# A long fused kernel: weight copies cut in pieces, opening tables on GpSimd, half of the opening's tiles turned by DMA, a later router in linear attention

**Profiler page.** One profiled execution on the slowest core, in us unless ns is written; L12 is line 12 of the kernel. 1 busy time (PEld: TensorE's weight loads), 2 busy tenths in 40 slices (PEclk: granted clock), 3 DMA queues, 4 the chain that ended last, 5 costly groups with the idle time before them and its releaser, 6 DMA issues.

```text
span 2797.1 us, 66120 instructions; the slowest of 8 cores (2781.3 to 2797.1 us)
## 1 busy us (share of the span) xinstructions
PE 2670.6 (95%) x24146; PEld 1431.2 (51%) x24514; DVE 980.9 (35%) x1804; ACT 1633.9 (58%) x1928; POOL 1022.4 (37%) x1120
## 2 busy tenths in 40 slices
PE   4998999999999997999999999999999999999999
PEld 3665666566666654444444444544444444444444
DVE  6222234322222232232222213778777622222221
ACT  5898999999999997132333322566555533223332
POOL 5554455544444450231243303333334432232221
PEclk9999999999999999999999999999999999999999
DMA  6244435523123356974566215344436672564220
GB/s 157 39 82 66 76 77 114 101 76 74 36 68 79 89 114 125 250 157 98 113 136 136 76 49 153 104 113 126 110 91 144 123 171 76 118 129 106 80 74 31
DMA packets 292246, 289.39 MB, mean 103 GB/s; under 512 B 207776, under 2 KB 228320, under 8 KB 291808
## 3 DMA queue, kind: packets, MB, share of 16 engines
q1 hardware_dynamic: 265360, 224.01, 30.6%
q0 software_dynamic: 26576, 61.14, 14.6%
HBM read 216.12 MB, written 71.30 MB: 103 GB/s over the span
## 4 chain that ended last, share of the span: by engine, by line
PE 87%; DVE 4%; issue 4%; ACT 2%; DMA 2%; SPq 1%; POOL 1%; DVEq 0%; ACTq 0%; POOLq 0%
PE wide L1204 16%; PE wide L1182 15%; PE bank L1098 11%; PE wide L1078 10%; PE wide L1223 8%; PE bank L1049 7%; PE wide L1238 5%; PE bank L1053 4%; PE bank L1296 3%; PE bank L1058 3%; PE bank L1238 2%; DVE qts L1620 1%; DMA x_res<-xin 1%; PE wide L1268 1%; DVE qsub L1651 1%
## 5 line engine op out<-in xcount | busy, mean ns | idle before, releaser
L1752 ACT ACTIVATE e_sb<-wide 128x1024 bf16<-128x1024 f32 x1024 | 971.1, 1045 | 86.0 <-PE wide L1078 65.4
L1760 ACT ACTIVATE h_sb<-wide,b1f 128x512 bf16<-128x512 f32 x256 | 175.8, 687 | 481.8 <-PE wide L1182 481.8
L1182 PE MATMUL wide<-f_xnT,w1s 128*128 128x512 bf16 x2006 | 445.1, 379 | 2.2
L1204 PE MATMUL wide<-h_sb,w2s 128*128 128x512 bf16 x2006 | 443.4, 379 | 2.2
L1098 PE MATMUL bank<-v_h,e_sb 128*128 128x65 bf16 x8192 | 349.2, 194 | 17.0 <-issue 14.8
L1098 PEld LDWEIGHTS bank<-v_h,e_sb 128*128 128x128 bf16 x8192 | 286.3, 98 | 127.2 <-issue 126.7
L1078 PE MATMUL wide<-q_h,k_h 64*128 64x256 bf16 x4096 | 320.7, 273 | 8.0 <-ACT e_sb L1752 5.3
L1182 PEld LDWEIGHTS wide<-f_xnT,w1s 128*128 128x128 bf16 x2048 | 199.9, 98 | 241.2 <-issue 0.9
L1204 PEld LDWEIGHTS wide<-h_sb,w2s 128*128 128x128 bf16 x2048 | 200.5, 98 | 239.7
L1600 DVE SCALAR_TENSOR_TENSOR f_xt<-wide,f_xt 128x512 f32<-128x512 f32 x128 | 88.6, 692 | 552.9 <-PE wide L1223 483.3
L525 POOL TENSOR_TENSOR rt<-rsw,sin_t 128x512 bf16<-128x512 bf16 x126 | 145.4, 1154 | 360.9 <-DMA rsw<-raw 360.9
(11 more groups left out here) (240 smaller groups left out, 2973.5 us busy)
## 6 DMA issues: line engine op xcount, KB each, us to landing
f_xt<-xs SPq DMA_DIRECT2D x64, 512.0 KB, 4.3
x_res<-xin SPq DMA_DIRECT2D x44, 512.0 KB, 5.6
rsw<-raw SPq DMA_DIRECT2D x512, 32.0 KB
xs<-x_res SPq DMA_DIRECT2D x32, 512.0 KB, 5.0
xs<-f_xt SPq DMA_DIRECT2D x32, 512.0 KB, 4.9
b_xt<-xs SPq DMA_DIRECT2D x32, 512.0 KB, 3.6
xs<-b_xt SPq DMA_DIRECT2D x32, 512.0 KB, 3.1
yout<-f_xt SPq DMA_DIRECT2D x32, 512.0 KB, 4.8
```

Source lines behind the costliest of these rows:

```text
L1182: ins = t.matmul(half[fc % 2], f.w1[s][:, c, fc * 128:(fc + 1) * 128], f.xnT[G % 2][:, c, :], start=(c == 0), stop=(c == NCH - 1))
L1204: ins = t.matmul(half[2 + jc % 2], f.w2[s][fc // 8][:, fc % 8, jc * 128:(jc + 1) * 128], f.h[:, fc, :], start=(fc == 0), stop=(fc == NFC - 1))
L1752: a.activation(e_sb[i % NE][:], wide[i % 3][:].rearrange("p a b -> p (a b)"), AF.Exp, scale=INV_SCALE_A).then_inc(sm["ex"], N("ex", i))
L1760: a.activation(F_[n].h[:, fc, :], half[fc % 2], AF.Gelu, bias=b1f[:, s, fc:fc + 1]).then_inc(sm["hev"], N("hev", (n, G, fc)))
```

**Timings so far.**

| what | value |
|---|---|
| median of three runs | 2795.22 us |
| the profiled execution, its own time | 2798.61 us |
| its span, slowest core (core 2) | 2797.1 us |
| spans of the eight cores | 2781.3 to 2797.1 us |
| TensorE matmul busy | 2670.6 us (95%) |
| ScalarE busy | 1633.9 us (58%) |
| GpSimd busy | 1022.4 us (37%) |
| VectorE busy | 980.9 us (35%) |
| TensorE's share of the chain that ended last | 87% |

**Task.**

```python
# S = 2048 tokens, D = 1024, 16 heads of 64; two sequences per core
x = x + attn_a(layernorm(x))      # softmax attention; q, k, v with bias, rotary tables cos/sin, then @ Wo.T
x = x + ffn(layernorm(x))         # router on the last token picks expert e = argmax of 8;
                                  #   0.3 * ((gelu(x @ W1[e] + b1) @ W2[e] + b2) @ Wo + bo), + its own input
x = x + attn_b(layernorm(x))      # causal linear attention, buckets of 64: softmax(q), elu(k) + 1,
                                  #   running sums of k and of k^T v; weights Wq, Wk, Wv, Wo as bf16
x = x + ffn(layernorm(x))         # the same weights and a router of its own
```

**Modification.** The two copies of weights become sixteen, each of 128 rows, issued every eighth half-step of iterations 1 to 4 in place of one in iteration 2 and one in 3. In the opening the arithmetic of the rotary tables goes from VectorE to GpSimd (where two fused operations become two each), in five parts between the tiles' scales; TensorE spreads the tables after four projections instead of between the transposes. Tiles 8 to 15 are turned by DMA on the sync queue into the same place, the odd ones of them normalised on VectorE. In linear attention the router's load stands later in the sync queue, its steps and the gathers come one turn later, its VectorE steps stand elsewhere in the turn, and the turn by DMA of the extra tiles for the last feed-forward is asked for earlier.

```diff
+    def pool_tables(g, part):
+        if part == 0:
+            g.wait_ge(sm["tab"], V("tab", "col"))
+        def step(ins, key=None):
+            ins.then_inc(sm["tab"], N("tab", key))
+            g.wait_ge(sm["tab"], last("tab"))
+        def wrap(lim, cmp, fix):
+            step(g.tensor_single_scalar(tg1[:], tcb[:], float(lim), cmp))
+            step(g.tensor_tensor(tq[:], tq[:], tg1[:], fix))
+        if part == 0:
+            step(g.tensor_scalar(ang[:], pos[:], poff[:], fcol[:], ALU.add, ALU.mult))
+            step(g.tensor_scalar(tq[:], ang[:], float(1.0 / (2 * np.pi)), 0.5, ALU.mult, ALU.add))
+            step(g.tensor_copy(tqi[:], tq[:]))
+            step(g.tensor_copy(tq[:], tqi[:]))
+        elif part == 1:
+            step(g.tensor_scalar_mul(tcb[:], tq[:], -TWO_PI_HI))
+            step(g.tensor_add(tcb[:], tcb[:], ang[:]))
+            wrap(np.pi, ALU.is_gt, ALU.add)
+        elif part == 2:
+            wrap(-np.pi, ALU.is_lt, ALU.subtract)
+            step(g.tensor_scalar_mul(tcb[:], tq[:], -TWO_PI_HI))
+            step(g.tensor_add(ang[:], ang[:], tcb[:]))
+        elif part == 3:
+            step(g.tensor_scalar_mul(tq[:], tq[:], -TWO_PI_LO))
+            step(g.tensor_add(ang[:], ang[:], tq[:]))
+            step(g.tensor_scalar(ang[:], ang[:], float(np.pi), float(-np.pi), ALU.min, ALU.max), "ang")
+        else:
+            g.wait_ge(sm["sin"], V("sin", "half"))
+            step(g.tensor_mul(tcb[:], tsh[:], tsh[:]))
+            step(g.tensor_scalar(tcs[:, 0, :], tcb[:], -2.0, 1.0, ALU.mult, ALU.add), "cos")
+    def normed(tt):
...
-        for tt in range(13):
+        for tt in range(NT):
+            if tt in (0, 2, 4, 5, 9):
+                pool_tables(g, (0, 2, 4, 5, 9).index(tt))
             pool_rstd(g, (n, 0, tt))
         g.wait_ge(sm["sin"], V("sin", 2 * NG - 1))
         pool_rope(g, ("k", 0, 0))
-        for tt in (13, 14):
-            pool_rstd(g, (n, 0, tt))
-        pool_rope(g, ("q", 0, 0), tile=(n, 0, 15))
+        pool_rope(g, ("q", 0, 0))
         pool_rope(g, ("k", 0, 1))
         load_h(g, 1)
         for w in range(NIT * 32):
...
@@ -544,11 +587,14 @@
                     g.wait_ge(sm["fmm"], V("fmm", ("q", it, NG - 1)))
                     load_h(g, it + 2)
                 if it == 1:
-                    g.wait_ge(sm["lna"], V("lna", (n, 0, NT - 1)))
+                    g.wait_ge(sm["lna"], V("lna", (n, 0, NT - 2)))
+                    g.wait_ge(sm["lnd"], V("lnd", NT - 1))
                     load_w(g, n, "wo", w_o, dr["aWoT"])
-            if (it, w % 32) in ((2, 12), (3, 12)):
-                i = it - 2
-                g.dma_start(wcast[i], dr[("bWvT", "bWoT")[i]][:]).then_inc(sm[f"cw{i}"], N(f"cw{i}", 2, 16))
+            if 1 <= it < 5 and w % 8 == 7:
+                i, part = (it - 1) // 2, (it - 1) % 2 * 4 + w % 32 // 8
+                rows8 = slice(part * 128, part * 128 + 128)
+                g.dma_start(wcast[i, rows8, :], dr[("bWvT", "bWoT")[i]][rows8, :]
+                            ).then_inc(sm[f"cw{i}"], N(f"cw{i}", 2, 16))
             if (it, w % 32) == (9, 4):
                 pool_router_ones(g, 1, 0)
             for key in ln_stats_at(it, w % 32):
...
@@ -691,15 +737,15 @@
                 pool_rstd(g, (n, j + 2))
             if extra(j + 1) is not None:
                 pool_rstd(g, (3, extra(j + 1)))
-            if j == NT + 1:
+            if j == NT + 2:
                 pool_router_ones(g, 3, 0)
-            i = j - NT - 7
+            i = j - NT - 8
             if i == 0:
                 g.wait_ge(sm["rdv"], V("rdv", (3, 0, "idx")))
             if 0 <= i < 8:
                 gather_w1(g, 3, 0, range(i, i + 1))
                 gather_w2(g, 3, 0, range(i, i + 1))
-            elif i == 8:
+            if j == nj - 1:
                 for c in range(8, NFC):
                     if c < 11:
                         sem = ("bq_", "bk_", "bv_")[c - 8]
...
                 sy.dma_start(bk_c[:], dr["abk_fm"][:]).then_inc(sm["bk"], N("bk", n, 16))
                 sy.dma_start(bq_c[:], dr["abq_fm"][:]).then_inc(sm["bq"], N("bq", n, 16))
-        for unit in FIRST:
-            if unit in ROPED:
-                swap_rows(sy, unit)
+        behind = {9: ("k", 0, 0), 11: ("q", 0, 0), 13: ("k", 0, 1), 15: ("k", 0, 2)}
+        for tt in range(8, NT):
+            sem = "lnd" if tt % 2 else "lna"
+            sy.wait_ge(sm[sem], V(sem, tt if tt % 2 else (0, 0, tt)))
+            turn(sy, xT[tt // 4][:, :, tt % 4 * 128:(tt % 4 + 1) * 128], normed(tt), f"yt{tt}", tt)
+            if tt in behind:
+                swap_rows(sy, behind[tt])
+        swap_rows(sy, ("k", 0, 3))
         for w in range(NIT * 32):
             it = w // 32
             if it in (4, 5) and w % 8 == 5:
...
             store_x(sy, n, (n, k), b_xt[:, b_slot(k), :], k // NT, k % NT)
-            if k == NT:
-                stored(sy, (n, NT - 1))
-                load_router(sy, 3, 0)
             if k + 2 < nk:
                 sp_turn_q(sy, n, k + 2)
+            e = extra(k + 2)
+            if e is not None:
+                sp_turn_f(sy, 3, e)
             if k + 6 < nk:
                 stored(sy, (n, k))
                 load_b(sy, n, k + 6)
@@ -951,11 +1002,11 @@
                     sy.wait_ge(sm["lna"], V("lna", (3, e - 1)))
                 stored(sy, (n, e))
                 load_x(sy, 3, (3, "pre", e), "ldp", b_xe[:], 0, e)
-            e = extra(k + 3)
+            if k == NT:
+                stored(sy, (n, NT - 1))
+                load_router(sy, 3, 0)
             if k + 4 < nk:
                 sp_turn_b(sy, n, k + 4)
-            if e is not None:
-                sp_turn_f(sy, 3, e)
     def sp_program(sy):
         sp_attn_a(sy, 0)
...
@@ -1119,31 +1173,17 @@
                 flipped(t, tt)
             pe_unit(t, unit, 0, 8)
-        for tt in range(4):
+        for tt in range(8):
             flip_x(tt)
-        pe_tables(t, 0)
-        flip_x(4)
-        pe_tables(t, 1)
-        flip_x(5)
-        pe_tables(t, 2)
         first(("k", 0, 0), 0, 1, 2, 3)
-        flip_x(6)
-        pe_tables(t, 3)
-        flip_x(7)
         first(("v", 0, 0))
-        flip_x(8)
-        flip_x(9)
         first(("q", 0, 0))
-        flip_x(10)
+        first(("k", 0, 1), 4, 5, 6, 7)
+        for b in range(NG):
+            pe_tables(t, b)
         t.wait_ge(sm["sin"], V("sin", 2 * NG - 1))
-        first(("k", 0, 1), 4, 5, 6, 7)
-        flip_x(11)
-        flip_x(12)
         first(("v", 0, 1))
-        flip_x(13)
-        flip_x(14)
         first(("k", 0, 2), 8, 9, 10, 11)
-        flip_x(15)
         first(("k", 0, 3), 12, 13, 14, 15)
         pe_scores(t, 0)
         pe_scores(t, 1)
...
                 ins.then_inc(sm["om"], N("om", (n, p, hf)))
         for j in range(nj + 1):
-            p, step = j - 1, j - NT - 3
+            p, step = j - 1, {NT + 3: 0, NT + 5: 1, NT + 6: 2, NT + 7: 3}.get(j, -1)
             if p >= 0:
                 keysums(p)
...
-    def dve_tables(v, part):
-        def step(ins, key=None):
...
-            step(v.tensor_scalar_mul(tq[:], tq[:], -TWO_PI_LO))
-            step(v.tensor_add(ang[:], ang[:], tq[:]))
-            step(v.tensor_scalar(ang[:], ang[:], float(np.pi), float(-np.pi), ALU.min, ALU.max), "ang")
-        else:
...
-            step(v.tensor_mul(tcb[:], tsh[:], tsh[:]))
-            step(v.tensor_scalar(tcs[:, 0, :], tcb[:], -2.0, 1.0, ALU.mult, ALU.add), "cos")
     def dve_stats(v, key, x, ld, ldkey):
...
-        stats(5, 6, 7, 8, 9)
+        def apply(tt):
+            v.wait_ge(sm["lnr"], V("lnr", (n, 0, tt)))
+            if tt == 15:
+                v.wait_ge(sm["tr"], V("tr", (n, 0, 7)))
+            v.tensor_scalar(normed(tt), x_slot(0, tt)[0][:], rn[:, tt, 0:1], rn[:, tt, 1:2], ALU.mult, ALU.add
+                            ).then_inc(sm["lnd"], N("lnd", tt))
+        v.wait_ge(sm["tab"], V("tab", "poff"))
+        v.wait_ge(sm["frq"], V("frq", "col"))
+        v.tensor_copy(fcol[:], half[0][:, 0:1]).then_inc(sm["tab"], N("tab", "col"))
+        stats(0, 1, 2, 3, 4, 5, 6, 7, 8)
         flip_out(5)
-        stats(10)
+        stats(9, 10)
+        flip_out(7)
+        apply(9)
+        stats(11)
         v.wait_ge(sm["bk"], V("bk", n))
         v.wait_ge(sm["bq"], V("bq", n))
         v.wait_ge(sm["bv"], V("bv", n))
         dve_unit(v, ("k", 0, 0))
-        stats(11)
-        flip_out(7)
         stats(12)
+        apply(11)
         dve_unit(v, ("v", 0, 0))
-        flip_out(9)
-        stats(13)
+        stats(13, 14)
+        apply(13)
         dve_unit(v, ("q", 0, 0))
-        stats(14)
+        stats(15)
         dve_unit(v, ("k", 0, 1))
-        flip_out(11)
-        stats(15)
+        apply(15)
         dve_unit(v, ("v", 0, 1))
-        flip_out(13)
         dve_unit(v, ("k", 0, 2))
-        flip_out(15)
         dve_unit(v, ("k", 0, 3))
...
@@ -1640,8 +1652,8 @@
                 turned(p, 0)
                 turned(p, 1)
```

(76 more changed lines are left out.)

**Forecast.** After the opening TensorE was taken as nearly always busy, level with ScalarE's exponentials in softmax attention, so only stalls could be won: copies 8, router 3, opening 2, together 13 us, 2795.2 to 2782 us, range 2772 to 2792.

**After the run.** About level: a run takes 0.27% more time than it did.

The changed kernel takes 2803.73 us, the median of 14 executions, beside 2796.30 us for the kernel before, also 14 (a few of either ran over 2870 us at a lower clock; the ratio leaves them out). The ratio is 1.0027, 95% interval 1.0016 to 1.0039, so 7.5 us slower, with 4.5 to 10.9 inside the interval. The forecast was 13 us faster.

A forecast was written before the change was run, and what follows sets the result against it.

The forecast's parts named there:

- the price of the opening: Opening: VectorE's relief and GpSimd's added table work nearly cancel, with 2 us estimated as won.
- the two nearly cancel: Opening: VectorE loses tables and four PSUM copies, takes four normalisations; GpSimd gains up to 20 us; net 2 us won.
- strongest way to the other side: GpSimd's tables delay first rotation and last scales by 20 us, copy pieces still delay swaps: 2802 us; slower, chance 0.05.
- the 6 us of transposes: Opening: 64 of 128 transposes leave TensorE, 6 us of work, not the bound since TensorE idled 20.8 us for normalised tiles.
- The smaller copies: Softmax attention: row swaps wait behind whole-weight copies, 9.3 us lost; pieces of an eighth leave gaps, 8 us back.
- about 1 us for the pieces: Weight copies: about 1 us paid among the sixteen pieces, leaving 8 us expected back.
- The later router: Linear attention: TensorE waits at the router's steps and its clock falls; later steps wait less, 3 of 3.9 us won.
- the later gathers: Linear attention: gathers end one turn later with a little less slack before the feed-forward, priced at nothing.

**Why the prediction was wrong.**

**The main cause.** The opening is 17 us longer, and that outweighs what the smaller weight copies give back. With the whole opening put back as it was, and the other parts of the change kept, the kernel is 9 us faster than before (ratio 0.9968); with the changed opening it is 7.5 us slower (1.0027). The opening is worth 16.5 us (11 to 22 with both intervals), and the first exponential of softmax attention starts at 74.9 us instead of 57.9 on the mean of the cores. Most of it is the arithmetic of the rotary tables on GpSimd: with that alone back on VectorE the kernel is 13 us faster than the changed one (8 to 18).

**The step that failed** was the price of the opening. The forecast said of VectorE's relief and GpSimd's load that "the two nearly cancel" and took 2 us as won; the opening lost 16.5. The load itself was sized well: up to 20 us was forecast, and the 17 table operations take 18.8 us on GpSimd, where VectorE had needed 8.5 for its 15. The error was to set relief on one engine against load on another, when the two stand in one chain: VectorE's statistics, GpSimd's scale, ScalarE's or VectorE's normalisation of the tile. The waits of the first 62 us, in the kernel before:

```profile
POOL rn L492 <- DVE mv L1390: 13.1, 9, 3.3
ACT a_xn L1705 <- POOL rn L496: 4.2, 4, 1.6
```

and in the changed one:

```profile
POOL rn L494 <- DVE mv L1398: 4.3, 5, 1.1
ACT a_xn L1717 <- POOL rn L498: 12.4, 3, 4.9
ACT e_sb L1717 <- POOL rn L498: 3.8, 1, 3.8
```

GpSimd (POOL) had waited 13.1 us for VectorE's statistics (mv) and now waits 4.3: that is the relief, and it was real. But from 8.4 to 40.8 us GpSimd now has hardly a gap, and ScalarE (ACT) waits 16.6 us for scales (rn) after the first, counting 0.4 not shown here, where it had waited 4.2. With the table arithmetic back on VectorE alone, the first exponential came at 64.7 us and the kernel took 0.9980 of the time before. Making GpSimd's table operations 1.8 us shorter in all brought the first exponential 1.9 us forward. Putting them behind the first eight scales made it worse, 82.6 us, since GpSimd then idled for statistics first and did the tables after. What the forecast named as its strongest way to the other side, GpSimd's 20 us holding the first rotation and the last scales, with the time 2802 us, was this mechanism. It was given a chance of 0.05, though its size, 17 operations of 1151 ns, had already been added up. The other half of that case, pieces of the copies that still delay a swap, did not come about.

On this the Trainium skill, "GPSIMD Engine Reference", section 4.1 (Engine selection), advises VectorE for elementwise work, with GpSimd about twice as slow for two inputs and at about line rate for one. The trace agrees on the first, 1.26 us on GpSimd against 0.69 on VectorE for a 128x512 float32 sum. It does not agree on the second for operations with one constant, 1.51 us against 0.37 to 0.40; with two constants it is 0.62 against 0.43.

**Turning by DMA was priced at nothing.** The forecast looked at the 6 us of transposes taken from TensorE and found them, rightly, not to be the bound: TensorE had idled 20.8 us there for normalised tiles. It didn't ask what the turn costs the last tile. The sync queue of the changed kernel, in order of time (start, duration of the issues, instruction):

```profile
60.96 1.29 SPq L796 DMA_TRANSPOSE a_xT<-on  x1
62.34 2.44 SPq L829 DMA_DIRECT2D rsw<-raw  x4
64.88 1.26 SPq L796 DMA_TRANSPOSE a_xT<-on  x1
66.23 1.29 SPq L796 DMA_TRANSPOSE a_xT<-a_xn  x1
```

The last tile's path in the kernel before, its normalisation and the projection that needs it:

```profile
50.86 1.24 ACT L1705 ACTIVATE a_xn<-x_first,rn 128x1024 bf16<-128x1024 f32 x1 [0.75 <-POOL rn L496]
54.47 1.89 PE L1049 MATMUL wide<-a_xT,a_wh 128*128 128x512 bf16 x8 [1.33 <-DVE a_xT L1473]
```

and changed:

```profile
60.23 1.48 DVE L1489 TENSOR_SCALAR a_xn<-x_first,rn 128x1024 bf16<-128x1024 f32 x1 [1.06 <-POOL rn L498]
69.61 3.27 PE L1100 MATMUL wide<-a_xT,a_wh 128*128 128x512 bf16 x8 [6.82 <-DMA a_xT<-a_xn]
```

The last tile is normalised from 60.2 us, its turn waits behind four row swaps and another turn until 66.2, lands 3.1 us later, and the projection starts at 69.6. TensorE idles 6.8 us for it and then runs the eight matmuls in 3.3 us for 1.9: from 69.6 to 72.9 us its granted clock is 0.57 of full speed, mostly the lower of its two levels, 1.2 GHz, and it was 1.00 for the same matmuls before. From the start of the normalisation to that projection it took 3.6 us before and takes 9.4 now. So of the 16.5 us by which the first exponential is later in these two traces, 9.4 lie ahead of the last tile's normalisation, 5.8 in its turn and 1.4 behind. With the tables back on VectorE and the turns left to DMA, the last tile is normalised at 49.9 us, and 9.2 us go by to the projection at 59.1.

With the transposes back on TensorE and the tables left on GpSimd the kernel took 1.0004 of the time before, 6.4 us less than the changed one (1 to 12 with both intervals). The first exponential came no earlier there (75.0 us), since ScalarE then normalises the last tile only at 67.5 us (mean of the cores); the ninth came 2.9 us earlier (85.8 for 88.7), which the interval of the timed gain takes in. The two undone singly give 13 and 6.4 us, together 16.5; whether they overlap can't be told within the intervals.

**The smaller copies: right.** The reason held: small row swaps waited behind a whole weight's copy. On every core TensorE's work from 230 to 320 us rose, from between 77.0 and 82.9 us to between 88.5 and 89.6. The two copies took 21 us each to land, and a rotation on GpSimd waited 18.7 us for its swap behind the first; the sixteen pieces take 4.3 us in the median, and the stalls are gone. The forecast counted TensorE's lost time, 9.3 us in two windows of one core, and took off about 1 us for the pieces: 8 us. In the timed runs the copies and linear attention's part together gave 9 us (4.8 to 13.4), the copies alone 15 (2.5 to 28). The traces say more: from 230 to 320 us ScalarE's busy time rises from 77.0 to 89.8 us in the mean of the cores, 12.9 us, and the stretch from the first to the last exponential is 13.3 us shorter with the copies alone (1036.1 for 1049.4). TensorE's rises by 9.4, as it had worked partly at a lower clock (0.92 to 0.96 over that window) and so looked busier. But the trace of the kernel before was a long execution, 2789.7 us in the mean of the cores, where 17 others of that kernel took 2782.7. Whether that is the execution or the chip isn't known, so how much of the 13 us most executions lose is left open.

**The later router: nothing.** 3 us of the 3.9 us of waiting and low clock around the router's steps were to be won by placing them later. The hole moved by one turn and stayed as deep (21.97 us busy of 25, 21.80 before):

```profile
2104.50 3.61 PE L1336 MATMUL bank<-b_wo,af 128*128 128x512 bf16 x16 [3.03 <-DVE kp L1684]
```

TensorE waits 3.0 us for VectorE's k features (kp), and twelve small router operations, from 2100.1 to 2103.5 us, now stand just ahead of them on VectorE. Linear attention takes 500.1 us for 499.5; in the six kernels with the later router it took 498.2 to 501.2, in the one with only the copies changed 499.3. The forecast took "later" for "less waited for", with no row for it. That the later gathers cost nothing held: from the last residual to the last output it takes 545.1 us for 545.3.

In the timed runs the opening costs 16.5 us and the rest gives back 9, which leaves the 7.5 us measured. Both are differences from the same ratio, 0.9968, so the sum is no check of its own.

**What to carry to other kernels.**

Work moved from a busy engine to one that looks free must be priced by the chain that the receiving engine already serves: here GpSimd was 37% busy over the span, and every tile of the opening waited for it. Look at who waits for that engine in that stage. A transfer of megabytes on shared DMA engines is best cut up where small ones must pass, and its cost read at an engine whose busy time a lower clock does not inflate, and in more than one execution. And a milestone may hide a second path of the same length: keep a later milestone and the time beside it.

**What the runs showed of the hardware.**

On GpSimd a 128x512 float32 operation with one constant took 1.51 us, the same multiplication with a second constant that adds zero 0.62 us, and a comparison with one constant 1.52 but with a multiplication by one behind it 1.96. On VectorE the one-constant forms took 0.37 to 0.40 us. So the form counted by more than a factor of two in the multiplication, and the other way in the comparison. The first operation of the tables, an addition and a multiplication by two values per partition, took 0.77 us on GpSimd and 1.12 on VectorE. A DMA that turned 128x1024 bf16 held the sync queue for 1.23 to 1.34 us and landed 3.0 to 4.2 us after its issue, 3.2 in the median, and each of a row swap's four parts held the queue for 0.5 to 0.6.
